# A two-layer graph kernel on one core: single rows read by byte offset, 32 offsets by one load, with ScalarE reading some of them

## The chip, the cores and the metric

The kernel runs on one core of a Trainium2 chip. The metric is the device time of one execution in microseconds (us). Three runs of the kernel before gave 1493.05, 1495.15 and 1496.55 us. The profiled execution took 1493.89 us, of which the trace covers a span of 1492.1 us. Times inside the kernel are counted from the start of that span.

## The reference

There are 100000 nodes with 48 features and 25000 edges, sorted by `dst`. Two layers follow each other, each added to its input:

```python
edge_index = jnp.stack([src, dst])
h = jnp.maximum(_layernorm(x, axis=-1), 0.0)
x = x + relu(segment_sum(edge_weight[:, None] * (h @ w)[src], dst) + b)
h = jnp.maximum(_layernorm(x, axis=-1), 0.0)
tmp = jnp.concatenate([h[dst], h[src], edge_attr_32], axis=1)
msg = relu(tmp @ W1 + b1) @ W2 + b2
x = x + segment_sum(msg, dst)
```

## The kernel before, in words

The edges stand in 196 tiles of 128, and four tiles make a group: 49 groups, `g` = 0 to 48. Node rows are 48 floats, 192 bytes. The work has three stages, and in each the edges go through group by group.

**Layer 1.** For each tile POOL (GpSimd) gathers the 128 rows `x[src]` by one indirect DMA (`gather1`, L271) into `cat`. DVE takes the mean out (`centre`, L379), ACT squares, DVE sums, ACT takes the root (`root`), DVE scales (`wh`). PE sums the edges of a group that share a `dst` (`node_sums`), multiplies by `w`, and ACT puts the result into one of 14 slots `tot` (`total1`). POOL then adds the four tiles of the group to the table `agg` in HBM by four accumulating indirect DMAs (`add`, L303). Before the adds of a group it waits until all adds of the group before have landed. The order on POOL is written out: 12 groups are gathered ahead (`AHEAD1`), then each turn is four adds of group `g` and some gathers of later groups (`between`, L295). The turns 46 to 48 have no gathers left.

**Between the layers.** POOL gathers the 196 tiles `agg[src]` (L279). Meanwhile SP, ACT and DVE take the whole node table through SBUF in 28 chunks of 128 x 1344 floats, and write the table `mid` and a copy of it into the output. The first four chunks of `x` lie in `node_x` before that stage begins.

**Layer 2.** As layer 1, with the rows `mid[dst]` gathered by POOL (L287; 7 groups ahead), a concatenation with the edge features and two matmuls. POOL adds into the output (L303).

**Single tiles by SP.** In the groups named by `BY_SP1` (layer 1) and `BY_SP2` (layer 2) POOL leaves the last tile out. SP reads its 128 rows instead, each by a DMA of its own whose row number lies in a register of SP (`read_rows`, L213): a load puts 16 numbers from SBUF into registers (L216), and then come 16 times a register operation that multiplies the number by the row's size and a DMA of one row (L220). SP goes through the named groups in turn and waits for nothing between. DVE's `centre` of such a group waits for the tile's 128 rows. After the layer 1 tiles SP issues one load of all edge features (L225) and the first four chunks of `x` (L228), then it waits for all adds of layer 1.

The numbers for layer 1 come as eight lines `src_line`, loaded by ACT at the start from single columns of `ids`. For layer 2 they are a piece of a line of `dst_line_i`, which has one group in each partition.

Of the kernel before, what the change touches and what calls it, by code (L numbers as in the profile page):

```python
# [4 lines left out]
N, D, E = 100000, 48, 25000  # L5
# [21 lines left out]

BY_SP1 = (18, 22, 27, 31, 35, 39, 44, 48)
BY_SP2 = (12, 16, 21, 25, 30, 34, 39, 43, 48)
LOAD = 16  # L30

# [3 lines left out]
def gnn_kernel(nc, x, ids, dst_rows, ew, ea, w, b, w1, b1, w2, b2, out):  # L35
# [14 lines left out]
    with ExitStack() as ctx:  # L50
# [30 lines left out]
        dst_line = sb("dst_line", [NG, GE])  # L81
        src_line = sb("src_line", [1, len(BY_SP1), P], i32)


        cat = sb("cat", [P, NT, 2 * D + DE])
        row = sb("row", [P, NT], i32)
        count = sb("count", [P, NT])


# [42 lines left out]

        first_ids_loaded, src_line_loaded = sem("first_ids_loaded"), sem("src_line_loaded")
        ids_loaded, weight_loaded, dst_loaded = sem("ids_loaded"), sem("weight_loaded"), sem("dst_loaded")
# [26 lines left out]

        src_rows_read, dst_rows_read = sems("src_rows_read", len(BY_SP1)), sems("dst_rows_read", len(BY_SP2))
        transposed, catT_ready = sem("transposed"), sem("catT_ready")
# [26 lines left out]

        def by_pool(by_sp, g):
            return GT - 1 if g in by_sp else GT

        def landed(by_sp, g):

            return 16 * sum(by_pool(by_sp, k) for k in range(g % RING, g + 1, RING))

        block = ctx.enter_context(nc.Block())

        @block.sync  # L200
        def _(sp):
            sp.dma_start(idx[:, 0, :], ids[:, 0:2 * GT]).then_inc(first_ids_loaded, 16)
            sp.dma_start(idx[:, 1:, :].rearrange("p g c -> p (g c)"), ids[:, 2 * GT:]).then_inc(ids_loaded, 16)
            sp.dma_start(dst_line_i[:, :], dst_rows.rearrange("(g e) -> g e", g=NG)).then_inc(dst_loaded, 16)
            sp.dma_start(weight[:, :], ew).then_inc(weight_loaded, 16)
            sp.wait_ge(zero_ready, 1)
            sp.dma_start(out_spare, zero).then_inc(spare_stored, 16)
            sp.dma_start(agg_spare, zero).then_inc(spare_stored, 16)
# [4 lines left out]
            def read_rows(line, column, table, last, done):  # L213

                for p in range(0, P, LOAD):
                    _, rows = nc.values_load_multi_w_load_instructions(  # L216
                        line[:, p:p + LOAD], engines=[mybir.EngineType.SP], min_val=0, max_val=last,
                        skip_runtime_bounds_check_because="ids name nodes of the table")
                    for k in range(LOAD):
                        sp.dma_start(column[p + k:p + k + 1, :], table[bass.ds(rows[k], 1), :]).then_inc(done, 16)  # L220
# [36 lines left out]
            for c in range(NC - COPY_LAG, NC):  # L257
                copy_out(c)
            for n, g in enumerate(BY_SP2):
                read_rows(dst_line_i[g:g + 1, GE - P:GE], cat[:, g * GT + GT - 1, 0:D], mid, NPAD - 1, dst_rows_read[n])  # L260
            sp.wait_ge(spare_stored, 32)
            sp.wait_ge(out_stored, 16 * NC)
            sp.wait_ge(two.added, 16 * NT)

        @block.gpsimd
        def _(pool):
# [27 lines left out]

            def between(g, ahead, by_sp):  # L295
                return [t for t in range(begun(g, ahead), begun(g + 1, ahead)) if t % GT < by_pool(by_sp, t // GT)]

# [16 lines left out]
            for g in range(NG):  # L314
                add(agg, one, g, g % TOTS)
                for t in between(g, AHEAD1, BY_SP1):
                    gather1(t)
# [10 lines left out]
            for g in range(NG):  # L328
                add(out, two, g, (NG + g) % TOTS)
                for t in between(g, AHEAD2, BY_SP2):  # L330
                    gather_dst(t)

        @block.vector
        def _(dve):
# [28 lines left out]
            dve.wait_ge(dst_loaded, 16)  # L363
            nc.vector.tensor_copy(dst_line[:, :], dst_line_i[:, :]).then_inc(line_ready, 1)  # L364
            dve.wait_ge(first_ids_loaded, 16)
# [21 lines left out]
            for g in range(NG):  # L387
                dve.wait_ge(one.gathered[g % RING], landed(BY_SP1, g))
# [39 lines left out]
            for g in range(NG + 2):  # L428
                if g < NG:
                    dve.wait_ge(src2.gathered[g % RING], 16 * GT * (g // RING + 1))  # L430
# [20 lines left out]
            for g in range(NG):  # L451
                dve.wait_ge(two.gathered[g % RING], landed(BY_SP2, g))
                if g in BY_SP2:
                    dve.wait_ge(dst_rows_read[BY_SP2.index(g)], 16 * P)
                centre(two, g, from_dst(g))
# [9 lines left out]
        def _(act):  # L465
            act.dma_start(b_sb[:, :], b.partition_broadcast(P)).then_inc(bias_loaded, 16)
            with nc.allow_non_contiguous_dma(reason="a column of indices becomes a line"):
                for n, g in enumerate(BY_SP1):
                    column = 2 * GT * g + GT - 1
                    act.dma_start(src_line[:, n, :], ids[:, column:column + 1].rearrange("p c -> c p")).then_inc(src_line_loaded, 16)  # L470
            act.wait_ge(masks_ready, 1)
# [21 lines left out]
            def total1(g):  # L493
# [5 lines left out]
                    .then_inc(one.tot_ready, 1)  # L499

            for g in range(NG):
# [35 lines left out]
        def _(pe):  # L537
# [24 lines left out]

            pe.wait_ge(masks_ready, 1)
            pe.wait_ge(line_ready, 1)
            spread_dst(0)
# [8 lines left out]
            pe.wait_ge(consts_loaded, 16 * (3 + GT))  # L574
            pe.wait_ge(ea_loaded, 16)
            pe.wait_ge(src2.h_ready, NG)
# [53 lines left out]
```

## Time and profile before

| | before |
|---|---|
| median of 3 runs | 1495.15 us |
| profiled execution | 1493.89 us, span 1492.1 us |
| POOL busy | 1168.8 us, 967 instructions |
| PE busy | 857.0 us |
| DVE, ACT busy | 574.4 and 321.9 us |
| layer 1's adds on POOL | 64.7 to 625.2 us |
| gathers between the layers | 626.8 to 873.1 us |
| layer 2's adds on POOL | 908.4 to 1485.3 us |

Busy time of POOL is the time in which it makes the descriptors of its indirect DMAs; the DMA engines move the data afterwards. Issuing a DMA from SP or ACT is not counted as busy; in the rows below such an issue stands under SPq or ACTq with the time that the queue's sequencer took for it.

### The profile page before, as it was taken

The page shows a single profiled execution, that of the slowest core. Times are in us where ns is not written, and L with a number is a line of the kernel's source. Part 1 is how long each engine was busy: PE and PEld are TensorE (multiplying, and loading weights), DVE is VectorE, ACT ScalarE, POOL GpSimd, SP SyncE. Part 2 cuts the span into 40 slices and gives each one's busy share as a digit, 9 for nine tenths or more (in the row PEclk, how much of TensorE's full clock was granted, in tenths as well). Part 3 has the DMA queues.
Part 4 walks back from the last instruction along what each step waited for, and adds up shares of the span by engine and source line. Part 5 has one row for each costly group of instructions (what it writes and reads, how often), then busy time and mean ns, then how long its engine had stood idle before and what let it go on. Part 6 is the DMA issues. An engine that isn't in the chain of part 4 may idle for free.

```text
span 1492.1 us, 16402 instructions
## 1 busy us (share of the span) xinstructions
PE 857.0 (57%) x2450; PEld 455.5 (31%) x2450; DVE 574.4 (38%) x2023; ACT 321.9 (22%) x968; POOL 1168.8 (78%) x967
## 2 busy tenths in 40 slices
PE   4677677644436452200000019999999997976884
PEld 1333333212212121100000015555555554543552
DVE  4445445333233232155655444423333332332331
ACT  2222222212122121123333112211122211211110
POOL 6788888888888886677777777888888888888885
PEclk9665665656555665555555558755676755676665
DMA  9622222222222227369999941222222222222221
GB/s 342 231 17 17 16 16 16 17 16 16 16 16 16 17 17 172 75 209 335 317 331 406 334 137 18 18 17 16 16 17 17 17 16 17 16 17 17 17 16 10
DMA packets 103500, 125.52 MB, mean 84 GB/s; under 512 B 74075, under 2 KB 83855, under 8 KB 103392
## 3 DMA queue, kind: packets, MB, share of 16 engines
q0 software_dynamic: 74720, 23.73, 19.3%
q1 hardware_dynamic: 26872, 100.58, 18.6%
q14 instruction: 88, 0.72, 0.2%
q10 hardware_dynamic: 1800, 0.16, 0.1%
q8 instruction: 20, 0.33, 0.1%
HBM read 76.02 MB, written 67.63 MB: 96 GB/s over the span
## 4 chain that ended last, share of the span: by engine, by line
POOL 55%; DMA 16%; issue 16%; PE 9%; ACT 1%; DVE 1%; POOLq 0%; DVEq 0%
POOL agg L303 17%; POOL summed_src L279 12%; POOL out_rows L303 12%; POOL cat L271 9%; DMA agg<-tot,row 9%; DMA out_rows<-tot,row 7%; POOL cat L287 5%; PE ps_sum L551 4%; PE ps_hid L588 2%; PE ps_hid L585 2%; DMA summed_src<-agg,idx 1%; PE ps_catT L581 1%; PE ps_dst L544 1%; PE ps_out L559 1%; ACT hid L533 1%
## 5 line engine op out<-in xcount | busy, mean ns | idle before, releaser
L551 PE MATMUL ps_sum<-same,wh 128*49 128x512 f32 (+3 forms) x392 | 216.3, 729 | 267.3 <-DVE wh L409 267.3
L303 POOL DMA_INDIRECT agg<-tot,row x196 | 308.3, 1573 | 72.1 <-issue 61.5
L303 POOL DMA_INDIRECT out_rows<-tot,row x196 | 308.3, 1573 | 64.8 <-issue 58.8
L279 POOL DMA_INDIRECT summed_src<-agg,idx x196 | 186.8, 953 | 61.1 <-issue 59.1
L271 POOL DMA_INDIRECT cat<-in_x,idx x188 | 183.2, 974 | 61.1 <-issue 46.4
L551 PE MATMUL ps_sum<-same,hid 128*128 128x512 f32 (+3 forms) x392 | 209.0, 707 | 33.6 <-ACT hid L533 33.6
L287 POOL DMA_INDIRECT cat<-mid,idx x187 | 182.1, 974 | 57.1 <-issue 45.2
L581 PE MATMUL ps_catT<-ident,cat 128*128 128x128 f32 x196 | 38.5, 329 | 309.3 <-DVE cat L425 309.2
L379 DVE TENSOR_REDUCE total<-cat 128x4 f32<-128x192 f32 x147 | 51.5, 350 | 402.1 <-DMA cat<-in_x,idx 214.9
L551 PEld LDWEIGHTS ps_sum<-same,wh 128*49 128x49 f32 x392 | 70.8, 195 | 401.8 <-DVE wh L409 261.1
L375 DVE TENSOR_SCALAR same<-ps_dst,dst_col 128x128 f32<-128x128 f32 (+3 forms) x392 | 188.1, 542 | 0.1
L491 ACT ACTIVATE sumT<-ps_sum 49x512 f32<-49x512 f32 (+1 forms) x98 | 58.2, 594 | 484.8 <-PE ps_sum L551 484.8
L551 PEld LDWEIGHTS ps_sum<-same,hid 128*128 128x128 f32 x392 | 114.2, 305 | 129.6 <-issue 74.6
L385 DVE TENSOR_REDUCE var<-sq 128x4 f32<-128x192 f32 x147 | 51.1, 347 | 266.1 <-ACT sq L481 266.1
L544 PE MATMUL ps_dst<-dst_line,ident 49*128 49x512 f32 x196 | 138.7, 794 | 6.7 <-DVE dst_line L364 6.7
L559 PEld LDWEIGHTS ps_out<-w_sb,sumT 49*128 49x128 f32 (+1 forms) x784 | 114.2, 215 | 76.8 <-ACT sumT L491 55.1
L581 PEld LDWEIGHTS ps_catT<-ident,cat 128*128 128x128 f32 x196 | 26.1, 170 | 313.7 <-issue 275.5
L559 PE MATMUL ps_out<-w_sb,sumT 49*128 49x49 f32 (+1 forms) x784 | 116.4, 296 | 1.4 <-ACT sumT L491 1.4
L481 ACT ACTIVATE sq<-xc 128x192 f32<-128x192 f32 x147 | 53.0, 361 | 249.4 <-DVE xc L380 249.3
L588 PEld LDWEIGHTS ps_hid<-w_sb,catT 128*128 128x128 f32 x392 | 75.7, 288 | 55.5 <-ACT catT L531 30.0
L588 PE MATMUL ps_hid<-w_sb,catT 128*128 128x128 f32 x392 | 88.9, 398 | 0.0
L585 PE MATMUL ps_hid<-b_sb,ones 1*128 1x512 f32 x98 | 76.8, 874 | 0.0
(54 smaller groups left out, 670.8 us busy)
## 6 DMA issues: line engine op xcount, KB each, us to landing
agg<-node_x SPq DMA_DIRECT2D x28, 672.0 KB, 12.8
node_x<-in_x SPq DMA_DIRECT2D x28, 672.0 KB, 8.4
node_agg<-agg SPq DMA_DIRECT2D x28, 672.0 KB, 7.0
mid<-node_x SPq DMA_DIRECT2D x28, 672.0 KB, 4.5
out_rows<-mid SPq DMA_DIRECT2D x28, 672.0 KB, 13.1
cat<-mid SPq DMA_DIRECT2D x1152, 0.2 KB
cat<-in_x SPq DMA_DIRECT2D x1024, 0.2 KB
agg<-tot,row POOLq DMA_INDIRECT x196, 3.1
```

The costliest lines, as they stand in the source:

```text
L271: pool.indirect_dma_start(cat[:, t, D:2 * D], None, x, bass.IndirectOffsetOnAxis(ap=idx[:, g, t % GT:t % GT + 1], axis=0))\
L279: pool.indirect_dma_start(summed_src[:, g % RING, t % GT, :], None, agg, bass.IndirectOffsetOnAxis(ap=idx[:, g, t % GT:t % GT + 1], axis=0))\
L287: pool.indirect_dma_start(cat[:, t, 0:D], None, mid, bass.IndirectOffsetOnAxis(ap=idx[:, g, c:c + 1], axis=0))\
L303: pool.indirect_dma_start(to, bass.IndirectOffsetOnAxis(ap=row[:, g * GT + t:g * GT + t + 1], axis=0), tot[:, slot, t * D:(t + 1) * D], No ...
L375: last = nc.vector.tensor_scalar(same_as(k, t), ps_dst[k % 2][:, 0:n], dst_col[:, g, t:t + 1], None, ALU.is_equal)
L491: nc.scalar.activation(sumT[0:height, g % 2, :], ps_sum[g % 2][0:height, :], ACT.Copy).then_inc(layer.sumT_ready, 1)
L544: nc.tensor.matmul(ps_dst[k % 2][:, :], ident[0:NG, g:g + 1].broadcast_to([NG, P]), dst_line[:, :], start=True, stop=True).then_inc(spread, 1)
L551: last = nc.tensor.matmul(ps_sum[g % 2][0:height, 0:n], left[:, t, :], same_as(k, t), start=t == GT - 1, stop=t == 0)
L559: last = nc.tensor.matmul(ps_out[g % 2][:, tile(t, width)], sumT[0:height, g % 2, tile(t)], right, start=True, stop=True)
L581: last = nc.tensor.transpose(ps_catT[:, tile(t)], cat[:, g * GT + t, :], ident[:, :])
L585: nc.tensor.matmul(ps_hid[:, :], ones[:, :], b1_sb[:, :, :].rearrange("a t n -> a (t n)"), start=True, stop=False)
L588: last = nc.tensor.matmul(ps_hid[:, tile(t)], catT[:, tile(t)], w1_sb[:, :], start=False, stop=t == GT - 1)
```

## The change

Each row number is made a byte offset beforehand. For layer 2 DVE multiplies `dst_line_i` by 192 once. For layer 1 DVE copies all `src` numbers as floats into `src_col`, PE transposes them in two pieces, and DVE multiplies them by 192 into `src_line`, one tile in each partition. The table and the column are seen as bytes, so the register's value goes into the DMA as it is. One load takes 32 offsets in place of 16.

SP reads 10 tiles of layer 1 in place of 8, and 11 of layer 2 in place of 9. ACT reads five tiles of layer 1, the third tile of the groups 13, 21, 29, 37 and 45: in each of the turns 3 to 42 it loads 16 offsets and issues 10 row DMAs ahead of `sums` and 6 behind it. POOL leaves these tiles out too.

The four chunks of `x` are no longer loaded by SP behind its tiles, but by ACT, one in each of the turns 12 to 15, and the edge features by ACT in seven pieces in the turns 16 to 22.

```diff
-BY_SP1 = (18, 22, 27, 31, 35, 39, 44, 48)
-BY_SP2 = (12, 16, 21, 25, 30, 34, 39, 43, 48)
-LOAD = 16
+BY_SP1 = (16, 19, 23, 27, 30, 34, 37, 41, 45, 48)
+BY_SP2 = (10, 13, 17, 21, 25, 28, 32, 36, 40, 44, 48)
+LOAD = 32
+BY_ACT1, FROM1, TURN1 = (13, 21, 29, 37, 45), 3, 16
+ROW = 4 * D
+EA_PIECES = 7
...
+        def read_from(eng, begins, first, column, table, done):
+
+            rows = in_bytes(table).rearrange("r d -> (r d)")
+            for k, begin in enumerate(begins):
+                eng.dma_start(in_bytes(column)[first + k:first + k + 1, :], rows[bass.ds(begin, ROW)].unsqueeze(0)).then_inc(done, 16)
...
-            sp.wait_ge(src_line_loaded, 16 * len(BY_SP1))
+            sp.wait_ge(src_line_ready, 2)
             for n, g in enumerate(BY_SP1):
-                read_rows(src_line[:, n, :], cat[:, g * GT + GT - 1, D:2 * D], x, N - 1, src_rows_read[n])
-            sp.dma_start(cat[:, :, 2 * D:], ea).then_inc(ea_loaded, 16)
+                t = g * GT + GT - 1
+                for first in range(0, P, LOAD):
+                    read_rows(sp, src_tile(t), first, LOAD, cat[:, t, D:2 * D], x, read_by_sp1[n])
...
-            sp.wait_ge(agg_begun, 16 * NC)
-            sp.wait_ge(spare_stored, 32)
-            for c in range(DENSE):
-                load_x(c)
             sp.wait_ge(one.added, 16 * NT)
...
+            nc.vector.tensor_copy(src_col[:, :].rearrange("p (g t) -> p g t", t=GT), idx[:, :, 0:GT]).then_inc(src_col_ready, 1)
...
+            nc.vector.tensor_scalar(dst_line_i[:, :], dst_line[:, :], float(ROW), None, ALU.mult).then_inc(dst_bytes_ready, 1)
+            dve.wait_ge(src_turned, 1)
+            nc.vector.tensor_scalar(src_line[:, 0, :], ps_catT[:, 0:P], float(ROW), None, ALU.mult).then_inc(src_line_ready, 1)
+            nc.vector.tensor_scalar(src_line[0:NT - P, 1, :], ps_hid[0:NT - P, 0:P], float(ROW), None, ALU.mult).then_inc(src_line_ready, 1)
...
                 if g in BY_SP1:
-                    dve.wait_ge(src_rows_read[BY_SP1.index(g)], 16 * P)
+                    dve.wait_ge(read_by_sp1[BY_SP1.index(g)], 16 * P)
+                if g in BY_ACT1:
+                    dve.wait_ge(read_by_act1[BY_ACT1.index(g)], 16 * P)
...
+            act.wait_ge(src_line_ready, 2)
             for g in range(NG):
                 square(one, g)
+                load_ahead(g - AHEAD1)
                 act.wait_ge(compared, g + 1)
...
                 root(one, g)
+                begins = x_begins(g)
+                x_rows(g, begins, 0, 10)
                 sums(one, g, D + 1)
+                x_rows(g, begins, 10, 6)
                 total1(g)
```

Three places of the order show the move. The first is SP where the reading of layer 1's tiles begins, behind the 28 stores that fill `agg` (L211); L216 is the load of the numbers, ISA the multiplication, L220 the DMA of one row. Before:

```order
L211 DMA agg<-node_x 128x1344 x28
L216 TENSOR_LOAD src_line
L220 ISA
L220 DMA cat<-in_x 1x48
L220 ISA
L220 DMA cat<-in_x 1x48
```

And with the change (L246 are the same stores, L219 the load, L228 the DMA of one row of 192 bytes):

```order
L246 DMA agg<-node_x 128x1344 x28
L219 TENSOR_LOAD src_line
L228 DMA cat<-in_x 1x192 x32
L219 TENSOR_LOAD src_line
L228 DMA cat<-in_x 1x192 x32
```

The multiplication is gone, and 32 rows follow a load where 16 did.

The second place is SP behind its last tile of layer 1, before the change (L225 are the edge features, L228 the chunks of `x`, L231 the first reads of `agg`, which wait for all adds):

```order
L220 ISA
L220 DMA cat<-in_x 1x48
L225 DMA cat<-in_ea 128x196x32
L228 DMA node_x<-in_x 128x1344 x4
L231 DMA node_agg<-agg 128x1344 x4
L249 DMA mid<-node_x 128x1344
```

And with the change (L258 and L272 are the reads of `agg` and the stores of `mid`):

```order
L219 TENSOR_LOAD src_line
L228 DMA cat<-in_x 1x192 x32
L258 DMA node_agg<-agg 128x1344 x4
L272 DMA mid<-node_x 128x1344
L258 DMA node_agg<-agg 128x1344
```

The two large loads have left this place.

The third place is ACT in one turn of layer 1. Before, any turn (L481 the square, L505 the counts, L485 the root, L491 the copy of the group's sums, L497 and L498 the result):

```order
L481 ACTIVATE sq<-xc 128x192
L505 ACTIVATE scalar_scratch,n_tiles<-same 128x128
L505 ACTIVATE scalar_scratch,n_tiles<-same 128x256
L505 ACTIVATE scalar_scratch,n_tiles<-same 128x384
L485 ACTIVATE std<-var,eps 128x4
L491 ACTIVATE sumT<-ps_sum 49x512
L497 ACTIVATE count<-ps_out 128x4
L498 ACTIVATE tot<-ps_out 128x192
```

And with the change turn 12, the first in which ACT also loads a chunk of `x` (L551):

```order
L512 ACTIVATE sq<-xc 128x192
L551 DMA node_x<-in_x 128x1344
L562 ACTIVATE scalar_scratch,n_tiles<-same 128x128
L562 ACTIVATE scalar_scratch,n_tiles<-same 128x256
L562 ACTIVATE scalar_scratch,n_tiles<-same 128x384
L516 ACTIVATE std<-var,eps 128x4
L219 TENSOR_LOAD src_line
L228 DMA cat<-in_x 1x192 x10
L522 ACTIVATE sumT<-ps_sum 49x512
L228 DMA cat<-in_x 1x192 x6
L528 ACTIVATE count<-ps_out 128x4
L529 ACTIVATE tot<-ps_out 128x192
```

The offsets' load, the 16 row DMAs and the chunk's load have come into ACT's turn; the order of its other work is as it was.

## Rows read from the trace of the kernel before

**Rows 1.** The page: the span, and busy time of each engine with its instructions.

```profile
span 1492.1 us, 16402 instructions
PE 857.0 (57%) x2450; PEld 455.5 (31%) x2450; DVE 574.4 (38%) x2023; ACT 321.9 (22%) x968; POOL 1168.8 (78%) x967
```

**Rows 2.** POOL's groups by line: busy us, mean ns, idle before and what ended it.

```profile
L303 POOL DMA_INDIRECT out_rows<-tot,row x196 | 308.3, 1573 | 64.8 <-issue 58.8 <-DMA out_rows<-tot,row 5.6 <-DVE tot L448 0.3
L303 POOL DMA_INDIRECT agg<-tot,row x196 | 308.3, 1573 | 72.1 <-issue 61.5 <-DMA agg<-tot,row 10.7
L271 POOL DMA_INDIRECT cat<-in_x,idx x188 | 183.2, 974 | 61.1 <-issue 46.4 <-DMA agg<-tot,row 10.4 <-DMA idx<-in_ids 4.1
L287 POOL DMA_INDIRECT cat<-mid,idx x187 | 182.1, 974 | 57.1 <-issue 45.2 <-DMA out_rows<-tot,row 11.6 <-DVE xc L380 0.3
```

**Rows 3.** POOL in order of time, end of layer 1: start, us, [idle before].

```profile
563.69 1.54 POOL L303 DMA_INDIRECT agg<-tot,row  x1 [0.30 <-issue]
...
568.15 0.94 POOL L271 DMA_INDIRECT cat<-in_x,idx  x1 [0.30 <-issue]
574.02 1.61 POOL L303 DMA_INDIRECT agg<-tot,row  x1 [4.92 <-DMA agg<-tot,row]
...
588.43 1.61 POOL L303 DMA_INDIRECT agg<-tot,row  x1 [3.38 <-DMA agg<-tot,row]
...
604.19 1.54 POOL L303 DMA_INDIRECT agg<-tot,row  x1 [0.30 <-issue]
608.08 1.54 POOL L303 DMA_INDIRECT agg<-tot,row  x1 [2.35 <-DMA agg<-tot,row]
```

**Rows 4.** SP's issues of layer 1 in order of time, merged: start, us.

```profile
44.91 517.01 SPq L220 DMA_DIRECT2D cat<-in_x  x1024
561.96 0.68 SPq L225 DMA_DIRECT2D cat<-in_ea  x1
562.75 17.32 SPq L228 DMA_DIRECT2D node_x<-in_x  x4
```

**Rows 5.** SP's row reads: five of layer 1 in time, then ns min/median/max.

```profile
560.07 1.85 SPq L220 DMA_DIRECT2D cat<-in_x  x5
...
L220 SPq FUSED_REGOPS  x2176: 37/37/51, 44.8 to 1418.4; - x198
...
L220 SPq DMA_DIRECT2D cat<-mid x1152: 217/218/517, 853.2 to 1418.5; - x192
L220 SPq MOVE cat<-in_x x1024: 29/29/38, 44.9 to 561.6; - x171
L220 SPq DMA_DIRECT2D cat<-in_x x1024: 224/225/1021, 44.9 to 561.7; - x171
...
L216 SPq TENSOR_LOAD <-src_line x64: 1219/1230/3783, 40.9 to 553.8; - x64
```

**Rows 6.** DVE's first work on the last group, layer 1 and layer 2, in order of time.

```profile
599.74 0.35 DVE L379 TENSOR_REDUCE total<-cat 128x4 f32<-128x192 f32 x1 [6.25 <-DMA cat<-in_x,idx]
...
1459.35 0.35 DVE L379 TENSOR_REDUCE total<-cat 128x4 f32<-128x192 f32 x1 [6.93 <-DMA cat<-mid,idx]
```

**Rows 7.** SP's reads of layer 2 in order of time, merged.

```profile
853.15 565.56 SPq L220 DMA_DIRECT2D cat<-mid  x1152
```

**Rows 8.** Stretch 60 to 261 us: busy time of DVE's L409 alone, one per turn.

```profile
60.00:261.00 201.00, 7.16 (x20) 0.61 0.24 17
```

**Rows 9.** ACT in order of time, one turn of layer 1.

```profile
272.08 0.59 ACT L491 ACTIVATE sumT<-ps_sum 49x512 f32<-49x512 f32 x1 [5.61 <-PE ps_sum L551]
274.06 0.17 ACT L497 ACTIVATE count<-ps_out 128x4 f32<-128x4 f32 x1 [1.39 <-PE ps_out L559]
```

**Rows 10.** The start: four one-partition loads by ACT, and SP's stores beside and after ACT's loads.

```profile
11.65 4.57 ACTq L477 DMA_DIRECT2D b_sb<-in_b  x4
...
L211 SPq DMA_DIRECT2D agg<-node_x x9: 517/1250/1422, 5.9 to 15.9; - x9
L211 SPq DMA_DIRECT2D agg<-node_x x19: 1191/1280/1360, 15.9 to 39.5; - x19
```

More of the change, by code:

```diff
@@ L189, in same_as, with by_pool, landed, in_bytes @@
             return same[:, k % 2, first:first + (t + 1) * P]
[L191 to L196, printed above, removed]
+        def by_pool(layer, t):
+            g, k = divmod(t, GT)
+            if layer is one:
+                return not (k == GT - 1 and g in BY_SP1 or k == GT - 2 and g in BY_ACT1)
+            return not (layer is two and k == GT - 1 and g in BY_SP2)
+        def landed(layer, g):
+            return 16 * sum(by_pool(layer, t) for k in range(g % RING, g + 1, RING) for t in range(k * GT, (k + 1) * GT))
+        def in_bytes(a):
+            return a.bitcast(mybir.dt.uint8)
+        def src_tile(t):
+            return src_line[t % P:t % P + 1, t // P, :]
+        def begins_of(eng, line, first, n, table):
+            _, begins = nc.values_load_multi_w_load_instructions(
+                line[:, first:first + n], engines=[eng.engine], min_val=0, max_val=(NPAD - 1) * ROW if table is mid else (N - 1) * ROW,
+                skip_runtime_bounds_check_because="ids name nodes of the table")
+            return begins
+        def read_from(eng, begins, first, column, table, done):
+            rows = in_bytes(table).rearrange("r d -> (r d)")
+            for k, begin in enumerate(begins):
+                eng.dma_start(in_bytes(column)[first + k:first + k + 1, :], rows[bass.ds(begin, ROW)].unsqueeze(0)).then_inc(done, 16)
+        def read_rows(eng, line, first, n, column, table, done):
+            read_from(eng, begins_of(eng, line, first, n, table), first, column, table, done)
         block = ctx.enter_context(nc.Block())
@@ L259, in _ @@
             for n, g in enumerate(BY_SP2):
-                read_rows(dst_line_i[g:g + 1, GE - P:GE], cat[:, g * GT + GT - 1, 0:D], mid, NPAD - 1, dst_rows_read[n])
+                if n == 0:
+                    sp.wait_ge(dst_bytes_ready, 1)
+                for first in range(0, P, LOAD):
+                    read_rows(sp, dst_line_i[g:g + 1, GE - P:GE], first, LOAD, cat[:, g * GT + GT - 1, 0:D], mid, read_by_sp2[n])
             sp.wait_ge(spare_stored, 32)
@@ L293, in begun, with between @@
                 return min(NT, GT * ahead + -(-g * (NT - GT * ahead) // (NG - LAG)))
-            def between(g, ahead, by_sp):
-                return [t for t in range(begun(g, ahead), begun(g + 1, ahead)) if t % GT < by_pool(by_sp, t // GT)]
+            def between(layer, g, ahead):
+                return [t for t in range(begun(g, ahead), begun(g + 1, ahead)) if by_pool(layer, t)]
             def add(to, layer, g, slot):
@@ L315, in _ @@
                 add(agg, one, g, g % TOTS)
-                for t in between(g, AHEAD1, BY_SP1):
+                for t in between(one, g, AHEAD1):
                     gather1(t)
@@ L329, in _ @@
                 add(out, two, g, (NG + g) % TOTS)
-                for t in between(g, AHEAD2, BY_SP2):
+                for t in between(two, g, AHEAD2):
                     gather_dst(t)
@@ L387, in _ @@
             for g in range(NG):
-                dve.wait_ge(one.gathered[g % RING], landed(BY_SP1, g))
+                dve.wait_ge(one.gathered[g % RING], landed(one, g))
                 if g in BY_SP1:
-                    dve.wait_ge(src_rows_read[BY_SP1.index(g)], 16 * P)
+                    dve.wait_ge(read_by_sp1[BY_SP1.index(g)], 16 * P)
+                if g in BY_ACT1:
+                    dve.wait_ge(read_by_act1[BY_ACT1.index(g)], 16 * P)
                 centre(one, g, from_src(g))
@@ L429, in _ @@
                 if g < NG:
-                    dve.wait_ge(src2.gathered[g % RING], 16 * GT * (g // RING + 1))
+                    dve.wait_ge(src2.gathered[g % RING], landed(src2, g))
                     passed(nc.vector.scalar_tensor_tensor(out=from_src(g), in0=summed_src[:, g % RING, :, :], scalar=0.0,
@@ L451, in _ @@
             for g in range(NG):
-                dve.wait_ge(two.gathered[g % RING], landed(BY_SP2, g))
+                dve.wait_ge(two.gathered[g % RING], landed(two, g))
                 if g in BY_SP2:
-                    dve.wait_ge(dst_rows_read[BY_SP2.index(g)], 16 * P)
+                    dve.wait_ge(read_by_sp2[BY_SP2.index(g)], 16 * P)
                 centre(two, g, from_dst(g))
@@ L466, in _ @@
             act.dma_start(b_sb[:, :], b.partition_broadcast(P)).then_inc(bias_loaded, 16)
[L467 to L470, printed above, removed]
             act.wait_ge(masks_ready, 1)
@@ L499, in total1, with x_begins, x_rows, load_ahead @@
                     .then_inc(one.tot_ready, 1)
+            def x_begins(g):
+                tile, done = divmod((g - FROM1) * TURN1, P)
+                if g < FROM1 or tile >= len(BY_ACT1):
+                    return []
+                return begins_of(act, src_tile(BY_ACT1[tile] * GT + GT - 2), done, TURN1, x)
+            def x_rows(g, begins, first, n):
+                tile, done = divmod((g - FROM1) * TURN1, P)
+                if begins:
+                    t = BY_ACT1[tile] * GT + GT - 2
+                    read_from(act, begins[first:first + n], done + first, cat[:, t, D:2 * D], x, read_by_act1[tile])
+            def load_ahead(n):
+                if n == 0:
+                    act.wait_ge(agg_begun, 16 * NC)
+                    act.wait_ge(spare_stored, 32)
+                if 0 <= n < DENSE:
+                    act.dma_start(node_x[:, n, :], x_v[:, bass.ts(n, CHUNK * D)]).then_inc(x_loaded[n], 16)
+                elif 0 <= n - DENSE < EA_PIECES:
+                    part = bass.ts(n - DENSE, NT // EA_PIECES)
+                    act.dma_start(cat[:, part, 2 * D:], ea[:, part, :]).then_inc(ea_loaded, 16)
+            act.wait_ge(src_line_ready, 2)
             for g in range(NG):
                 square(one, g)
+                load_ahead(g - AHEAD1)
                 act.wait_ge(compared, g + 1)
@@ L563, in _ @@
             pe.wait_ge(masks_ready, 1)
+            pe.wait_ge(src_col_ready, 1)
+            nc.tensor.transpose(ps_catT[:, 0:P], src_col[:, 0:P], ident[:, :])
+            nc.tensor.transpose(ps_hid[0:NT - P, 0:P], src_col[:, P:NT], ident[:, :]).then_inc(src_turned, 1)
             pe.wait_ge(line_ready, 1)
```

20 lines of the change are left out of this document (9 added, 11 removed).

## The prediction

> **What bounds the kernel now.** I read the page's busy times first. POOL has the highest share of the five engines, 1168.8 us in a span of 1492.1 [rows 1]. That alone leaves 22% idle, so the second view is POOL's groups by line with what ended the idle time. Nearly all of it is put down to "issue", a step of 0.30 us that stands ahead of almost every instruction [rows 2, 3]. 967 instructions times 0.30 us are 290 us, and 1168.8 + 290 = 1459 us: POOL never waits for work, except in a few places. So the kernel lasts as long as the list of POOL's indirect DMAs, and an edit is worth what it takes from that list or adds to POOL's few waits.
>
> The third view is POOL in order of time near the end of layer 1, where such waits stand. Ahead of the adds at 574.02 and 588.43 POOL was idle for 4.92 and 3.38 us, in place of 0.30, until the adds of the turn before had landed [rows 3]. SP's issues in order of time show what was in flight then: all edge features from 561.96 us, and the four chunks of `x` from 562.75 us [rows 4]. The two waits together cost 4.92 + 3.38 - 2 x 0.30 = 7.7 us. A turn without gathers shows the shortest possible distance between turns: its first add started 3.89 us after the last add of the turn before (604.19 to 608.08) [rows 3].
>
> **Gathers taken from POOL.** POOL leaves out seven more tiles in layer 1 (10 + 5 against 8) and two more in layer 2 (11 against 9). A gather at the end of a turn takes 0.94 us and the 0.30 ahead of it, 1.24 us [rows 3]; the mean over a group with its idle time is (183.2 + 61.1 - 4.1) / 188 = 1.28 us [rows 2]. I take 1.25 us: 9 x 1.25 = **11.3 us**, 8.8 of them in layer 1. By the rule that `between` follows, no turn up to 45 falls below two gathers. With two, the next turn is ready 1.85 us (the last add) and 2.6 us (two gathers) after that add began, 4.4 us, and that is above the 3.89 us that the landing asks for. So no part of the gain is eaten by a wait for adds.
>
> **The large loads moved to ACT.** The 7.7 us at 574 and 588 us go. The same bytes come back as four loads of 672 KB and seven of 448 KB, one per turn. Before, 5824 KB were in flight from 562 us on and disturbed adds until 588 us, so some 224 KB per us: a chunk takes 3.0 us and a piece of edge features 2.0. A load can hold an add back for at most its own time. A turn with three gathers has 1.85 + 3.8 - 3.89 = 1.8 us to spare, one with two 0.6. So the cost lies between nothing (the load falls into the turn's other part) and about 8 us (every load hits the last add: 4 x 1.2 and 7 x 0.2, more in the turns with two gathers). A last add is in flight for some 3.9 of a turn's 11 us; I take **1.5 us**.
>
> **SP's pace: what it costs if it is late.** Here the change can lose, since DVE takes the groups in turn and a tile that comes late stops the whole layer. One row takes 0.408 us now: five issues take 1.85 us, of which the last is 0.225, so the step is 1.63 / 4 [rows 5]. Its instructions take 37, 29 and 225 ns, so three gaps of 0.039 us. Without the register operation a row takes 0.408 - 0.037 - 0.039 = 0.332 us; I use 0.335.
>
> The load of 32 numbers is not in the trace. One of 16 takes 1.23 us [rows 5], 1.28 with its gap. If its time is a fixed one, 32 take 1.28 us; if it is proportional, 2.52. The nearest row is the load of 16 itself, and a load has some fixed part, so I take 1.65 and keep both ends.
>
> Now layer 1 of SP. Before: 517.0 us for 1024 rows and 63 loads [rows 4], which is 417.8 + 80.6 and 18.6 us of rest, mostly slow rows at the start while SP's stores of `agg` drain. After: 1280 rows x 0.335 = 428.8, 39 loads x 1.65 = 64.4, the rest 18.6: 511.8 us from 44.91, so the last tile comes at 557 us, with the loads' ends at 543 and 591. When is it needed? DVE began the last group at 599.74, waiting for POOL's gathers [rows 6]; POOL will be there 8.8 + 7.7 - 1.5 = 15.0 us earlier, at 585 us. So there are 28 us to spare by the middle value, and the whole proportional price would overshoot by 6.
>
> What else holds SP up? ACT now issues 640 row DMAs and eleven loads in that time. The trace shows ACT and SP side by side only at the start: four loads of a single partition by ACT took 4.57 us there, 1.14 each, where one by SP takes 0.225, while SP issued stores of 1.25 us each [rows 5, 10]. So an issue can wait for the other queue's. SP's stores, though, were no faster once ACT was done, 1.28 us against 1.25 [rows 10]. The bounds for SP are nothing and 640 x 0.225 = 144 us. I take 0.015 us for each row, 10 us, and 8 us for the loads, of which the edge features alone held SP's next issue for most of 17 us [rows 4]. That makes 575 us, 10 before the need: **no cost, but by a small margin**. From that point every us that SP is late is a us of the kernel.
>
> The Trainium skill, page "Perfetto Trace Analysis", section "DMA Instruction — HWDGE (DVE, Sync)", says that the block that makes descriptors is shared by the two issuing sequencers and locked by one at a time. Rows 10 agree that an issue waits; how long a one-row DMA holds the lock, no row shows.
>
> Layer 2's reads are roomier. 1152 rows took 565.56 us with 71 loads, from 853.15 [rows 7]. A row is 7 ns shorter there [rows 5], 0.401 us now and 0.328 after: 1408 x 0.328 + 43 x 1.65 + 12 = 545 us, so the last tile comes at 1398 us on the old clock, with the ends at 1382 and 1435; it is needed at 1459.35 [rows 6]. No cost, nor does ACT issue anything there.
>
> **ACT's turn.** The work behind POOL runs ahead: 20 turns in 201 us, 10.05 us each [rows 8], while POOL's turn is 4 x (1.57 + 0.30) and some three gathers, 11.2 us. ACT waits 5.61 us ahead of each group's sums and 1.39 us ahead of the counts [rows 9]. The load of 16 and ten rows take 1.28 + 3.35 = 4.6 us, inside the first wait; six rows take 2.0 us, against the sums' 0.59 and the wait's 1.39. So ACT's rows cost nothing; if a row on ACT took 0.45 us, 0.2 and 0.7 us would show, a turn of 11.0 us, and that is still not above POOL's. DVE's three new operations and PE's two transposes lie before 16 us, where POOL still gathers ahead until 64.7. They cost nothing.
>
> **Sum.** 11.3 + 7.7 - 1.5 = 17.5 us. The profiled execution took 1493.89 us, so 1476.4; the median of the runs is 1495.15, 1.26 above it, and I predict **1477.6 us** against the median.
>
> **The rivals.**
>
> *SP late at the last groups of layer 1 (slower).* The place is DVE's `centre` of group 48, or of an earlier named group. For it speak the unknown load of 32 and the unknown meeting of ACT's and SP's issues; against it SP's unchanged pace beside ACT at the start. With proportional loads (591 us), 0.05 us for each of ACT's rows (32 us) and 8 us for its large loads SP ends at 631, 46 us after the need: 1477.6 + 46 = 1524 us. It begins to cost when SP ends after 585 us, and makes the kernel slower from 603 us on. Chance 0.30, of which less than half below 603: faster 0.12, same 0.04, slower 0.14.
>
> *The loads on ACT disturb POOL as much as they did before.* All of the 8 us comes: 1477.6 + 6.5 = 1484 us. For it speaks that adds landed late as soon as such loads were in flight [rows 3, 4], against it that each is now an eighth of those bytes or less. Chance 0.09, faster.
>
> *The row does not get shorter.* The register operation may lie in the shadow of the DMA's issue. Then 1280 rows take 522 us, SP ends at 44.91 + 522 + 64.4 + 18.6 + 18 = 668 us, 83 after the need: 1560 us. The rows speak against it, since the three instructions stand behind each other and add up [rows 5]. Chance 0.02, slower.
>
> *A load's price goes by its registers, far above the trace's.* If each register took 0.2 us, the 39 loads of 32 would take 250 us in place of 64, and the kernel some 176 us more, 1650 us. But 16 of them took 1.23 us, 0.077 each [rows 5]. Chance 0.01, slower. The Trainium skill, page "Runtime: NRT & Kernel Launch", section "Instruction fetch mechanics", gives about 200 ns per register as the price of such a load; the trace disagrees.
>
> **Chances and range.** The forecast has 0.58. Within 0.2%, 3.0 us, is about what three runs of this kernel cannot tell from no change. Faster 0.58 + 0.12 + 0.09 = 0.79; same 0.04; slower 0.14 + 0.02 + 0.01 = 0.17. The likeliest case alone spans 1474 to 1482 us, by the loads' bounds below and the median's spread. For 8 in 10 the range goes up to the point where SP's lateness has eaten the gain: **1473 to 1494 us**.
>
> **What would show it.** Layer 1's last add on POOL should come some 15 us earlier than before, and the whole end 17.5 us earlier. In SP's reads no register operation should stand, a row every 0.335 us, and a load of 32 between 1.2 and 2.5 us. SP's last row of layer 1 should be issued before 585 us, and DVE's wait for the last group should end by a POOL gather. ACT's wait ahead of the sums should shrink to about 1 us, with turns not above 11 us. POOL's idle time ahead of the adds (L329) should lose the 4.92 and 3.38 and show small ones, if any, between 140 and 300 us. The prediction is wrong if SP's row or load is dearer than its bound, or if POOL's single instructions become slower beside more row DMAs, which no row of before can show.

## The result, and the profile after

The changed kernel took **1475.65 us** (median of 4 runs, 1474.41 to 1476.27), the kernel before 1495.27 us in the runs beside it (4 runs, 1493.05 to 1496.55): a ratio of 0.9869, 95% interval 0.9852 to 0.9886. The prediction was 1477.6 us, so it held. The profiled execution took 1476.27 us with a span of 1474.5, 17.6 us less than before in both; the sum had said 17.5. That the two agree to 0.1 us is luck: the medians differ by 19.6 us, and the interval of the ratio alone reaches from 17.0 to 22.1 us.

The page of the changed kernel, its span and busy times, against [rows 1]:

```profile
span 1474.5 us, 16524 instructions
PE 862.2 (58%) x2452; PEld 457.4 (31%) x2452; DVE 575.1 (39%) x2027; ACT 321.1 (22%) x968; POOL 1162.8 (79%) x958
```

POOL has nine instructions fewer and is still the engine with the highest share. Its groups by line (busy us, mean ns, idle before and what ended it), against [rows 2]; L329 are the adds, L297 and L313 the gathers of layer 1 and 2:

```profile
L329 POOL DMA_INDIRECT agg<-tot,row x196 | 308.0, 1571 | 65.1 <-issue 57.4 <-DMA agg<-tot,row 6.5 <-ACT tot L529 1.2
L313 POOL DMA_INDIRECT cat<-mid,idx x185 | 181.2, 979 | 56.4 <-issue 45.8 <-DMA out_rows<-tot,row 10.7
L297 POOL DMA_INDIRECT cat<-in_x,idx x181 | 177.3, 980 | 58.2 <-issue 47.6 <-DMA agg<-tot,row 6.7 <-DMA idx<-in_ids 3.3
```

The idle time ahead of layer 1's adds has gone from 72.1 to 65.1 us. Where it went is seen in POOL's order of time (start, us, [idle before]), against [rows 3]; these are the first adds of the four turns with the longest idle times, of two turns where such waits stood before (572.86 and 582.98), and the first gather between the layers:

```profile
200.54 1.61 POOL L329 DMA_INDIRECT agg<-tot,row  x1 [0.92 <-DMA agg<-tot,row]
...
235.25 1.61 POOL L329 DMA_INDIRECT agg<-tot,row  x1 [0.91 <-DMA agg<-tot,row]
...
572.86 1.61 POOL L329 DMA_INDIRECT agg<-tot,row  x1 [0.30 <-issue]
...
582.98 1.61 POOL L329 DMA_INDIRECT agg<-tot,row  x1 [0.30 <-issue]
...
592.53 1.54 POOL L329 DMA_INDIRECT agg<-tot,row  x1 [2.35 <-DMA agg<-tot,row]
...
601.92 1.54 POOL L329 DMA_INDIRECT agg<-tot,row  x1 [2.30 <-DMA agg<-tot,row]
...
610.85 1.02 POOL L305 DMA_INDIRECT summed_src<-agg,idx  x1 [1.84 <-DMA agg<-tot,row]
```

The waits of 4.92 and 3.38 us are gone, and in their place stand two of 0.92 and 0.91 in the time in which ACT's loads arrive, shown here by line (L551 the chunks of `x`, L554 the edge features; count, ns min/median/max, first and last start in us):

```profile
L551 ACTq DMA_DIRECT2D node_x<-in_x x4: 368/368/369, 144.7 to 175.5; - x4
...
L554 ACTq DMA_DIRECT2D cat<-in_ea x7: 407/408/415, 185.2 to 246.1; - x7
```

The gathers between the layers begin at 610.85 us; before they began at 626.8. That is 16.0 us of the 17.6.

SP's issues in order of time, against [rows 4] and [rows 7]:

```profile
47.89 516.37 SPq L228 DMA_DIRECT2D cat<-in_x  x1280
...
838.63 558.98 SPq L228 DMA_DIRECT2D cat<-mid  x1408
```

DVE's first work on the last group of either layer, against [rows 6]:

```profile
584.10 0.35 DVE L412 TENSOR_REDUCE total<-cat 128x4 f32<-128x192 f32 x1 [5.94 <-DMA cat<-in_x,idx]
...
1442.81 0.35 DVE L412 TENSOR_REDUCE total<-cat 128x4 f32<-128x192 f32 x1 [7.09 <-DMA cat<-mid,idx]
```

SP is done with layer 1 at 47.89 + 516.37 = 564.3 us, 20 us before DVE takes up the last group, and with layer 2 at 1397.6, 45 us before. Both waits of DVE end by a gather of POOL (`idx` in the row), not by a row of SP. SP's and ACT's reads by line, ns min/median/max, against [rows 5] (L219 is the load of the offsets, 32 on SP and 16 on ACT):

```profile
L228 SPq MOVE cat<-in_x x1280: 29/29/38, 47.8 to 564.0; - x183
L228 SPq DMA_DIRECT2D cat<-in_x x1280: 227/228/1128, 47.9 to 564.0; - x183
...
L228 ACTq DMA_DIRECT2D cat<-in_x x640: 234/235/749, 55.1 to 516.1; - x160
...
L219 SPq TENSOR_LOAD <-src_line x40: 2119/2182/6818, 41.0 to 551.8; - x40
L219 ACTq TENSOR_LOAD <-src_line x40: 1219/1224/4742, 50.2 to 508.5; - x40
```

No register operation stands there any more. A load of 32 takes 2.18 us. With 39 of them at 2.2, gap included, and the same 18 us of rest as before, a row takes (516.4 - 86 - 18) / 1280 = 0.322 us. The median step from one row's start to the next says the same: 0.322 us here, 0.408 before.

One turn of ACT in order of time, against [rows 9]:

```profile
269.41 3.54 ACTq L228 DMA_DIRECT2D cat<-in_x  x10
274.65 0.59 ACT L522 ACTIVATE sumT<-ps_sum 49x512 f32<-49x512 f32 x1 [5.61 <-PE ps_sum L611]
274.72 1.86 ACTq L228 DMA_DIRECT2D cat<-in_x  x6
276.92 0.17 ACT L528 ACTIVATE count<-ps_out 128x4 f32<-128x4 f32 x1 [1.68 <-PE ps_out L619]
```

The ten rows lie inside the 5.61 us, and the six inside `sums` (0.59) and the wait for the counts. The stretch 60 to 261 us, DVE's once-a-turn operation alone, against [rows 8], still holds 20 turns of 10.05 us:

```profile
60.00:261.00 201.00, 7.20 (x20) 0.62 0.38 47
```

### The profile page after: what moved, and what is told of

Same layout as the page of the kernel before. It is cut to its first block, busy times and chain, and to the rows that moved or that the text cites. A ratio compares the mean times of both kernels' runs of the same rounds, so it can differ in the third digit from the quotient of the medians.

```text
span 1474.5 us, 16524 instructions
## 1 busy us (share of the span) xinstructions
PE 862.2 (58%) x2452; PEld 457.4 (31%) x2452; DVE 575.1 (39%) x2027; ACT 321.1 (22%) x968; POOL 1162.8 (79%) x958
## 4 chain that ended last, share of the span: by engine, by line
POOL 45%; PE 23%; issue 14%; DMA 11%; ACT 4%; DVE 3%; POOLq 0%; ACTq 0%; DVEq 0%
POOL agg L329 15%; POOL summed_src L305 12%; PE ps_sum L611 11%; POOL out_rows L329 8%; POOL cat L297 6%; DMA agg<-tot,row 5%; DMA out_rows<-tot,row 4%; POOL cat L313 4%; PE ps_hid L651 3%; PE ps_hid L648 3%; PE ps_dst L604 2%; PE ps_out L619 2%; PE ps_catT L644 1%; ACT hid L593 1%; ACT scalar_scratch L562 1%
## 5 line engine op out<-in xcount | busy, mean ns | idle before, releaser
L329 POOL DMA_INDIRECT agg<-tot,row x196 | 308.0, 1571 | 65.1 <-issue 57.4
L329 POOL DMA_INDIRECT out_rows<-tot,row x196 | 308.0, 1571 | 64.0 <-issue 58.5
L313 POOL DMA_INDIRECT cat<-mid,idx x185 | 181.2, 979 | 56.4 <-issue 45.8
L297 POOL DMA_INDIRECT cat<-in_x,idx x181 | 177.3, 980 | 58.2 <-issue 47.6
```

The source lines that it names most:

```text
L297: pool.indirect_dma_start(cat[:, t, D:2 * D], None, x, bass.IndirectOffsetOnAxis(ap=idx[:, g, t % GT:t % GT + 1], axis=0))\
L313: pool.indirect_dma_start(cat[:, t, 0:D], None, mid, bass.IndirectOffsetOnAxis(ap=idx[:, g, c:c + 1], axis=0))\
L329: pool.indirect_dma_start(to, bass.IndirectOffsetOnAxis(ap=row[:, g * GT + t:g * GT + t + 1], axis=0), tot[:, slot, t * D:(t + 1) * D], No ...
```

## The experiments

Chips differ by a few tenths of a per cent (the kernel before ran at 1493.76, 1495.48 and 1494.16 us beside the experiments), so versions of different chips are compared by their ratios to it; 0.001 is 1.5 us, and each ratio's interval is about 0.0015 to either side, so that a difference of two ratios is known to some 3 us.

**loads_only: the kernel before, with the loads alone moved to ACT.**

```diff
+EA_PIECES = 7
...
-            sp.dma_start(cat[:, :, 2 * D:], ea).then_inc(ea_loaded, 16)
...
-            for c in range(DENSE):
-                load_x(c)
...
                 square(one, g)
+                load_ahead(g - AHEAD1)
```

> The kernel before with one part of the change alone: the four chunks of x and the edge features are loaded by ACT, one a turn; row addresses and tiles as before. Theory (POOL's list and its waits set the time): the waits of 4.92 and 3.38 us at 574 and 588 us go and about 1.2 us of small ones come at 145 to 250 us, so 6.5 us less than before: 1488.7 us where before gives 1495.2. Rival (the loads never cost anything, all of the gain is from the tiles): no change within 1.5 us.

Measured: 1485.9 us, ratio 0.9947 (0.9934 to 0.9961), 7.9 us less. POOL's adds of layer 1 by line:

```profile
L299 POOL DMA_INDIRECT agg<-tot,row x196 | 308.0, 1571 | 64.7 <-issue 61.8 <-DMA agg<-tot,row 2.4 <-ACT tot L494 0.6
```

The idle time fell from 72.1 to 64.7 us, with no gather taken away. So the two waits were worth about their 7.7 us, and the loads on ACT cost next to nothing here: the longest wait ahead of a turn's adds while they arrive is 0.47 us, 0.17 above the usual step. What the whole change gives beyond this, 0.0078 or 11.7 us to some 3 us, is left for the gathers: the sum had 11.3.

**loads_back: the changed kernel, with the loads behind SP's tiles again.**

```diff
+            sp.dma_start(cat[:, :, 2 * D:], ea).then_inc(ea_loaded, 16)
...
+            for c in range(DENSE):
+                load_x(c)
             sp.wait_ge(one.added, 16 * NT)
...
-                load_ahead(g - AHEAD1)
```

> The changed kernel with the loads of x and of the edge features put back behind SP's tiles of layer 1. Theory: they start at 564 us and hold up the adds of the last turns, where three turns have no gathers to cover it: 7 to 11 us more than the changed kernel, 1483 to 1487 us, with POOL idle for 4 us or more ahead of two or three groups of adds. Rival (all of the gain is from the tiles): within 1.5 us of the changed kernel's 1475.7.

Measured: 1482.54 us, ratio 0.9915 (0.9901 to 0.9928), 6.9 us above the changed kernel. POOL in order of time, and SP behind its last tile:

```profile
576.06 1.61 POOL L334 DMA_INDIRECT agg<-tot,row  x1 [4.87 <-DMA agg<-tot,row]
...
590.18 1.61 POOL L334 DMA_INDIRECT agg<-tot,row  x1 [4.31 <-DMA agg<-tot,row]
```

```profile
563.90 0.68 SPq L260 DMA_DIRECT2D cat<-in_ea  x1
565.01 17.33 SPq L255 DMA_DIRECT2D node_x<-in_x  x4
```

The two waits are back, at the first turns behind the loads' issue. They go with the loads, whichever way the rows are read.

**no_act_tiles: the changed kernel without ACT's five tiles,** which POOL gathers again.

```diff
-BY_ACT1, FROM1, TURN1 = (13, 21, 29, 37, 45), 3, 16
+BY_ACT1, FROM1, TURN1 = (), 3, 16
```

> The changed kernel with ACT reading no tile; POOL gathers the five itself. Theory: five gathers of 1.25 us come back on POOL, 6.3 us more than the changed kernel, 1482 us. SP's last row of layer 1 is issued at 564 us as with ACT's rows if the two queues do not hold each other up, at 550 us or earlier if each of ACT's 640 rows cost SP 0.02 us or more. Rival (the tiles are worth nothing, only the loads count): within 1.5 us of 1475.7.

Measured: 1479.97 us, ratio 0.9907 (0.9892 to 0.9923), 0.0038 or 5.7 us above the changed kernel (4.3 by the medians, on different chips). Five gathers are worth 6.3. SP in order of time:

```profile
48.05 515.61 SPq L228 DMA_DIRECT2D cat<-in_x  x1280
```

Without 640 row DMAs and 40 loads on ACT, SP needs 515.61 us in place of 516.37. So ACT's rows hold SP up by 0.8 us in all. The 10 us that the prediction put aside for it were not needed.

**sp_late: the changed kernel, with 160 further rows read by SP ahead of its tiles,** into buffers that nobody uses.

```diff
             sp.wait_ge(src_line_ready, 2)
+            for n in range(5):
+                begins = begins_of(sp, src_tile(n), 0, LOAD, x)
+                for k, begin in enumerate(begins):
+                    p = (n * LOAD + k) % P
+                    sp.dma_start(in_bytes(late if n < 4 else late2)[p:p + 1, :], in_bytes(x).rearrange("r d -> (r d)")[bass.ds(begin, ROW)].unsqueeze(0)).then_inc(late_read, 16)
             for n, g in enumerate(BY_SP1):
...
```

> The changed kernel with 160 more row reads by SP ahead of its layer 1 tiles, into a buffer that nobody uses: SP's last row comes some 62 us later, at 626 us, where DVE took up the last group at 584. Theory (from the need on, each us that SP is late is a us of the kernel): 40 us more, 1516 us. Rival (the groups' lead over POOL's adds absorbs it): less than 10 us more. Rival (each of the ten tiles stops the layer anew): well over 62 us.

Measured: 1516.23 us, ratio 1.0137 (1.011 to 1.0163). SP in order of time, and POOL's long waits in order of time:

```profile
118.59 509.55 SPq L231 DMA_DIRECT2D cat<-in_x  x1280
```

```profile
489.05 1.61 POOL L338 DMA_INDIRECT agg<-tot,row  x1 [7.11 <-ACT tot L538]
...
540.14 1.61 POOL L338 DMA_INDIRECT agg<-tot,row  x1 [5.95 <-ACT tot L538]
...
591.33 1.61 POOL L338 DMA_INDIRECT agg<-tot,row  x1 [7.22 <-ACT tot L538]
...
643.35 1.54 POOL L338 DMA_INDIRECT agg<-tot,row  x1 [23.67 <-ACT tot L538]
```

SP ends at 628.1 us, 44 after DVE's need of 584.1, and the kernel is 40.6 us longer. POOL waits for totals, which it never did for long before. Both rivals of this run fell, the lead that absorbs the lateness and the layer that stops anew for each tile. This is the rival "SP late" of the prediction: its mechanism exists, and the loss is close to the lateness beyond the need; only the point at which it begins was not reached. row_numbers, below, gives a second point.

**load16: the changed kernel with loads of 16.**

```diff
-LOAD = 32
+LOAD = 16
```

> The changed kernel with 16 offsets by one load on SP in place of 32. The traces give 1.23 us for 16 and 2.18 for 32, so a tile's loads take 8 x 1.28 = 10.2 us in place of 8.9: SP's last row of layer 1 moves from 564 to 577 us, still ahead of 584. Theory: no change within 1.5 us. Rival (SP's reading already touches the path somewhere in the layer): 5 to 13 us more.

Measured: 1476.19 us, ratio 0.9874 (0.9858 to 0.9891): no difference. SP in order of time, and its loads by line:

```profile
44.64 536.72 SPq L228 DMA_DIRECT2D cat<-in_x  x1280
```

```profile
L219 SPq TENSOR_LOAD <-src_line x80: 1155/1260/3612, 40.9 to 574.9; - x80
```

Twice the loads cost SP 536.72 - 516.37 = 20.4 us, and it ends at 581.4, just ahead of the need. The loads of 32 buy margin, and no time.

**row_numbers: the changed kernel with row numbers in place of byte offsets,** so that a register operation stands ahead of each row again.

```diff
-                eng.dma_start(in_bytes(column)[first + k:first + k + 1, :], rows[bass.ds(begin, ROW)].unsqueeze(0)).then_inc(done, 16)
+                eng.dma_start(column[first + k:first + k + 1, :], table[bass.ds(begin, 1), :]).then_inc(done, 16)
...
-            nc.vector.tensor_scalar(dst_line_i[:, :], dst_line[:, :], float(ROW), None, ALU.mult).then_inc(dst_bytes_ready, 1)
+            nc.vector.tensor_scalar(dst_line_i[:, :], dst_line[:, :], 1.0, None, ALU.mult).then_inc(dst_bytes_ready, 1)
```

> The changed kernel with row numbers in place of byte offsets: the register operation stands ahead of every row DMA again, on SP and on ACT; tiles and loads as changed. Theory: a row costs 0.073 us more, so SP's last row of layer 1 comes 93 us later, 73 after the need, and that of layer 2 103 us later on its own, 58 after its need: 69 + 57 = 126 us more than the changed kernel, about 1600 us. Rival (the operation lies in the shadow of the DMA's issue): within 5 us of 1475.7.

Measured: 1641.21 us, ratio 1.0971 (1.0953 to 1.0989). SP in order of time, its register operations by line, and POOL's adds by line:

```profile
48.12 625.64 SPq L227 DMA_DIRECT2D cat<-in_x  x1280
```

```profile
L227 SPq FUSED_REGOPS  x2688: 37/37/51, 48.0 to 1608.5; - x192
```

```profile
L328 POOL DMA_INDIRECT agg<-tot,row x196 | 307.7, 1570 | 150.7 <-ACT tot L528 93.1 <-issue 56.7 <-DMA agg<-tot,row 0.9
L328 POOL DMA_INDIRECT out_rows<-tot,row x196 | 307.9, 1571 | 143.7 <-DVE tot L482 88.2 <-issue 55.5
```

The operation of 37 ns makes a row (625.64 - 516.37) / 1280 = 0.085 us longer, not 0.073 (the median step is 0.408 us again, 0.322 without it). SP ends layer 1 at 673.8 us, 90 after the need, and both layers come to wait: POOL's idle time ahead of the adds grows by 150.7 - 65.1 = 85.6 and 143.7 - 64.0 = 79.7 us, together the 165 us that the kernel lost. That is again nearly one us for each us of lateness. The direction was as expected, the size (126 us) was not, since the row's price was too low. The byte offsets are what makes 26 single tiles affordable; with the register operation the same list of tiles is 9.7% slower than the kernel before.

**act_seven: the changed kernel with seven tiles by ACT, 24 rows a turn.**

```diff
-BY_ACT1, FROM1, TURN1 = (13, 21, 29, 37, 45), 3, 16
+BY_ACT1, FROM1, TURN1 = (13, 18, 25, 32, 36, 43, 47), 3, 24
...
-                x_rows(g, begins, 0, 10)
+                x_rows(g, begins, 0, 16)
                 sums(one, g, D + 1)
-                x_rows(g, begins, 10, 6)
+                x_rows(g, begins, 16, 8)
```

> The changed kernel with seven tiles read by ACT in place of five, 24 rows a turn in place of 16 (16 ahead of the sums, 8 behind). Theory: two gathers less on POOL, 2.5 us less, 1473.2 us, if ACT's turn stays under POOL's 11 us: the load of 24 takes about 1.7 us and 16 rows 5.7, some 1.5 us more than the wait of 5.61 us holds beside it, so a turn of up to 11.5 us, which the lead of 36 us at turn 0 covers. Rival (ACT's turn becomes the bound): POOL waits for the results of groups in the middle of layer 1, and the time is the same or 5 to 20 us more.

Measured: 1480.68 us, ratio 0.9905 (0.9889 to 0.9922), 5 us more than the changed kernel where 2.5 less were expected. The theory of this run fell. POOL in order of time shows new waits ahead of a turn's first add:

```profile
90.14 1.61 POOL L329 DMA_INDIRECT agg<-tot,row  x1 [3.29 <-DVE row L446]
...
102.31 1.61 POOL L329 DMA_INDIRECT agg<-tot,row  x1 [1.10 <-DMA agg<-tot,row]
```

Five more of 0.84 to 1.60 us follow up to 365 us. The seven together are 8.0 us above 0.30 each; the two in the changed kernel are 1.2. That outweighs the two gathers. The page puts three of the seven down to DVE or ACT, but the semaphore events say otherwise: each of these adds starts 0.80 us after the last add of the turn before has landed, as the waits of 4.92 and 3.38 us before did, and the totals and row numbers of its group had been written 37 us or more earlier. So the recorded rival, ACT's turn as the bound, fell too. Two causes were left: fewer gathers to cover the landing of the adds, or adds that land later beside more rows of ACT.

**act_extra: the changed kernel, with eight further rows a turn read by ACT.** POOL's list stays as it is, ACT issues as many rows a turn as in act_seven.

```diff
...
                     read_from(act, begins[first:first + n], done + first, cat[:, t, D:2 * D], x, read_by_act1[tile])
+                    if first:
+                        read_from(act, begins[:8], (g - FROM1) * 8 % P, late, x, late_read)
```

> The changed kernel, but in each of the turns 3 to 42 ScalarE reads eight further rows into a buffer that nobody uses, behind the sums: 24 rows a turn, as with seven tiles, but POOL's list of gathers stays as it is with five. Theory: row DMAs of ScalarE that are under way when a turn's adds land make these land later. Then adds of the turns 9 to 20, which landed 3.1 to 4.5 us after the start of the last add with 16 rows a turn (mean 3.8), land as late as with seven tiles (mean 4.6), and POOL's waits for adds grow; as three gathers cover 1.8 us, and two 0.6, the kernel becomes some 1 to 3 us slower, 1477 to 1479 us. Rival: the 5 us that seven tiles cost came from the gathers that were missing, since a turn with two or fewer covers less of the usual landing, and the rows have nothing to do with it. Then landing stays at a mean of 3.8 us and the time at 1475.7 us, within 0.5.

Measured: 1478.21 us, ratio 0.9895 (0.9878 to 0.9912), 3.9 us above the changed kernel by ratios (to some 3.6 us, so barely clear of nothing), 2.6 by medians. POOL's adds by line, and one of its waits in order of time:

```profile
L332 POOL DMA_INDIRECT agg<-tot,row x196 | 307.7, 1570 | 69.7 <-issue 57.1 <-DMA agg<-tot,row 8.2 <-ACT tot L532 3.8
```

```profile
202.15 1.61 POOL L332 DMA_INDIRECT agg<-tot,row  x1 [1.52 <-DMA agg<-tot,row]
```

How long the adds of a turn took to land is worked out from the trace's semaphore events: from the start of a turn's last add to the last increment that it and its neighbours make. In turns 9 to 20 ACT's loads arrive, in those kernels in which ACT issues them; in turns 21 to 38 no kernel here has such loads in flight. Means in us, and the longest of turns 9 to 20 (the expectation had put the changed kernel at 3.8; counted this way it is 3.68):

| kernel | ACT's rows a turn | ACT's loads | turns 9 to 20 | longest | turns 21 to 38 |
|---|---|---|---|---|---|
| before | 0 | no | 3.08 | 3.18 | 3.11 |
| no_act_tiles | 0 | yes | 3.21 | 3.80 | 3.14 |
| loads_only | 0 | yes | 3.28 | 4.33 | 3.09 |
| loads_back | 16 | no | 3.18 | 3.34 | 3.21 |
| load16 | 16 | yes | 3.45 | 4.08 | 3.18 |
| changed kernel | 16 | yes | 3.68 | 4.46 | 3.20 |
| act_seven | 24 | yes | 4.57 | 5.17 | 3.44 |
| act_extra | 24 | yes | 4.74 | 5.64 | 3.32 |

With POOL's list unchanged the landing rises as in act_seven, so more rows of ACT delay it and not the missing gathers; the rival falls. But in these turns the rows do little by themselves: 16 a turn without the loads give 3.18, and once the loads are over 24 give 3.3 to 3.4. Loads without rows give 3.2 to 3.3. It is the two together that hold the adds back. The first turns, ahead of all loads of ACT, are another place: in turn 0 the landing takes 4.9 us with 16 rows and no loads (loads_back), 5.8 to 6.1 with 24, and 3.1 to 3.2 without rows; with 24 it is still 3.9 to 5.7 in turn 2, with 16 it is 3.2. Of the 8.0 us of act_seven 3.8 stand there, ahead of the turns 2 and 3. Why the rows alone do it at the start stays open.

POOL's waits in the first 300 us are 5.9 us above 0.30 each, 4.7 more than in the changed kernel. The page puts two of them down to totals (`ACT tot`, 2.6 us). They are waits for landing as well: all seven adds start 0.80 us after the adds before have landed, and their totals had been written 26 us or more earlier, though ACT's turn had risen to 201 / 17 = 11.8 us.

## Why the prediction was right, step by step

- **The bound.** POOL's list is what the kernel lasts. The nine gathers were put at 11.3 us; the whole change less the loads gives 11.7 (loads_only), and five of them 5.7 against 6.3 (no_act_tiles), each to some 3 us. act_seven shows where this ends: with later landings, two gathers less made the kernel slower.
- **The large loads.** 7.7 us were forecast; moving them alone gave 7.9, moving them back cost 6.9.
- **The loads on ACT.** 1.5 us were taken between 0 and 8. The two waits of 0.92 and 0.91 us are 1.2 above 0.30 each. With the loads alone they were 0.3 together (loads_only), so most of the 1.2 comes only with ACT's rows beside the loads, for which the sum had no term; that 1.5 fits so well is in part luck. The rival "the loads disturb as much as before" fell: most turns have to spare what one load can delay.
- **SP's pace.** This was the step with the small margin, and its terms were off in both directions. SP ended at 564.3 us, where 575 was forecast: it began 3.0 us later, a row took 0.322 in place of 0.335 us (-16.6 us), a load with its gap 2.2 in place of 1.65 (+21.4 us, inside the bounds of 1.28 and 2.52), and of the 18 us for meeting ACT's issues 0.8 came. The need was at 584.1 for 585 forecast. So the margin was 20 us and not 10; the errors of row and load nearly cancel, which is luck, and the wider margin comes from the 17 us that ACT's issues did not cost. With all proportional loads and ACT's rows at their dear price the rival would have been true, and sp_late shows what it costs.
- **The register operation.** That it adds to the row, and doesn't hide in its shadow, was right; it was worth 0.085 us and not 0.073 to 0.076, its 37 ns and a gap of some 50 ns where 39 were taken.
- **ACT's turn.** That the rows cost ACT's turn nothing was right: 20 turns in 201 us, as before. What they do to the landing of POOL's adds was not asked. That ACT's wait ahead of the sums would shrink to about 1 us was wrong. It is 5.61 us in the row, as before, since the rows are issued while the engine stands idle, and the view counts that as waiting.
- **What the sum did not hold.** Between the layers the profiled run lost 1.7 us (the first add of layer 2 comes 14.3 us earlier, where the first gather between the layers came 16.0 earlier); its gathers took 960 ns in the mean and 953 before. Layer 2 gave 3.0 where two gathers are 2.5. These cancel within what two profiled executions may differ by.

The price of a load is now known at four sizes: medians of 0.73, 1.22, 1.69 and 2.18 us for 8, 16, 24 and 32 offsets, about 0.06 us each and 0.25 fixed. The rival of 0.2 us a register is out. The Trainium skill, page "Runtime: NRT & Kernel Launch", section "Instruction fetch mechanics", gives about 200 ns per register for such a load; the measurement disagrees. The page "Perfetto Trace Analysis" of the Trainium skill, section "DMA Instruction — HWDGE (DVE, Sync)", says that the block that makes descriptors is shared by the two issuing sequencers. If that holds ACT's and SP's issues up here, it is by little: no_act_tiles shows that 640 rows of 192 bytes by ACT cost SP 0.8 us in 516.

Which share each part has in the 19.6 us of the medians is settled to about 3 us, by the ratios' intervals. No version tried here is faster than the changed kernel.

## What to carry to other kernels

Where one engine's list of instructions is the length of the kernel, price an edit by what it takes from that list, and check every helper that takes over work by one question: when is it done, and when is its result wanted? An issue loop that runs a thousand times is worth cleaning of a single 37 ns operation, since that decided here between 1.3% faster and 9.7% slower. A large transfer off the waiting engine's list can still cost 3 to 5 us in each wait for something that lands beside it; cut it into pieces and put these where the waiting engine has time to spare, and, by the landings measured here, not beside many small DMAs. And where a wait is put down to an engine, look up when that engine had really finished: here the releaser named was several times not the one.

## What the hardware showed that was not expected

- Row DMAs issued by ACT delay the landing of POOL's accumulating adds where ACT's large loads arrive at the same time: 3.1 us with neither, 3.2 to 3.3 with either alone, 3.5 to 3.7 with the loads and 16 rows a turn, 4.6 to 4.7 with the loads and 24. Once the loads are over 24 rows a turn give 3.3 to 3.4; in the first turns rows alone delay the adds too (4.1 to 6.1 us in turn 0). SP's row DMAs, one each 0.41 us or some 27 in a turn of 11.2 us, are there in the kernel before too and leave it at 3.08. Why stays open; no run here moves the rows or the loads alone to another queue.
- This, and not ACT's own time, set how many tiles ACT could take in the runs tried: in act_seven the waits for adds cost more than the two gathers saved. Rows by ACT only in the turns after its loads were not tried.
- Two queues that issue DMAs of one row side by side hardly slow each other: SP took 516.37 us with ACT's 640 rows and 515.61 without.
